# The row of maxima in gated cross-attention: one row at partition 64 becomes 64 equal rows at partition 0

## What was changed

The rows of `qb` and `kb` trade places and the single row becomes 64 rows. Maxima now fill rows 0 to 63 of `qb`, against rows of -1/64 in `kb` (64 products of -1/64 and the same maximum add up to minus the maximum); query highs and key lows move to rows 64 to 127. Line 310 therefore contracts over 128 rows. GpSimd's copy of the first batch of query highs gets two waits.

```diff
--- before.py
+++ after.py
@@ -100,9 +100,9 @@
         tg = sb("tg", [P, 2])
 
         qa = sb("qa", [P, H, P], F16)
-        qb = sb("qb", [OW, H, P], F16)
+        qb = sb("qb", [P, H, P], F16)
         ka = sb("ka", [P, J], F16)
-        kb = sb("kb", [OW, J], F16)
+        kb = sb("kb", [P, J], F16)
         vm = sb("vm", [P, JT, VW], F16)
         v32 = sb("v32", [P, CT, OW])
         mx = sb("mx", [P, H], F16)
@@ -194,7 +194,7 @@
             for i in range(1, len(QBATCH)):
                 hs = slice(2 * QBATCH[i][0], 2 * QBATCH[i][1])
                 sp.wait_ge(qh_ready, i + 1)
-                sp.dma_start(qb[0:DH, hs, :], qa[0:DH, hs, :]).then_inc(qb_copied[i - 1], 16)
+                sp.dma_start(qb[DH:P, hs, :], qa[0:DH, hs, :]).then_inc(qb_copied[i - 1], 16)
             sp.dma_start(wof2[:, :, :], wof2_d.rearrange("p (k d) -> p k d", d=DIM)).then_inc(ld_o, 16)
             sp.dma_start(wgus[:, :], wgus_d).then_inc(ld_g, 16)
             sp.dma_start(wd[:, :, :], wd_d.rearrange("p (k d) -> p k d", d=DIM)).then_inc(ld_d, 16)
@@ -225,7 +225,9 @@
 
             a, b = QBATCH[0]
             pool.wait_ge(qh_ready, 1)
-            nc.gpsimd.tensor_copy(qb[0:DH, 2 * a:2 * b, :], qa[0:DH, 2 * a:2 * b, :]).then_inc(qb_ready, 1)
+            pool.wait_ge(consts, 9)
+            nc.gpsimd.tensor_copy(qb[DH:P, 2 * a:2 * b, :], qa[0:DH, 2 * a:2 * b, :]).then_inc(qb_ready, 1)
+            pool.wait_ge(qb_ready, 1)
 
             for n in range(SPLIT):
                 if n not in DVE_LOWS:
@@ -492,7 +494,7 @@
 
             def row_of_maxima(u):
                 act.wait_ge(crow_done, u + 1)
-                nc.scalar.activation(qb[DH:OW, 2 * u:2 * u + 2, :], bC[0:1, 0:2 * P].rearrange("p (h q) -> p h q", h=2),
+                nc.scalar.activation(qb[0:DH, 2 * u:2 * u + 2, :], bC[0:DH, 0:2 * P].rearrange("p (h q) -> p h q", h=2),
                                      ACT.Copy).then_inc(crow_ready, 1)
 
             def output_transposed(u):
@@ -604,7 +606,7 @@
                 return done[0]
 
 
-            nc.vector.memset(kb[DH:OW, :], -1.0)
+            nc.vector.memset(kb[0:DH, :], -1.0 / DH)
             nc.vector.memset(sel[:, E:E + 1], 1e-20)
 
 
@@ -686,7 +688,7 @@
 
             query_lows(0)
             dve.wait_ge(ka_ready, 1)
-            nc.vector.tensor_tensor(kb[0:DH, :], b_k[0:DH, :], ka[0:DH, :], ALU.subtract).then_inc(kb_ready, 1)
+            nc.vector.tensor_tensor(kb[DH:P, :], b_k[DH:P, :], ka[DH:P, :], ALU.subtract).then_inc(kb_ready, 1)
             maxima(0)
             dve.wait_ge(vh_ready, 1)
             nc.vector.tensor_tensor(vm[:, :, OW:VW], b_v[:, 0:JT * DH].rearrange("p (t d) -> p t d", d=DH), vm[:, :, 0:DH],
```

## The program it belongs to

```python
def xattn(x, context, ln_g, ln_b, cln_g, cln_b, Wq, Wkv, Wo, Wff1, Wff2):   # 16 heads of 64, one key/value head
    xn, cn = layer_norm(x, ln_g, ln_b), layer_norm(context, cln_g, cln_b)
    q = (xn @ Wq).reshape(b, n, 16, 64).transpose(0, 2, 1, 3) * 64 ** -0.5
    kv = cn @ Wkv
    k, v = kv[..., :64], kv[..., 64:]
    sim = jnp.einsum('bhid,bjd->bhij', q, k)
    attn = jax.nn.softmax(sim, axis=-1)
    out = jnp.einsum('bhij,bjd->bhid', attn, v)
    out = out.transpose(0, 2, 1, 3).reshape(b, n, 1024) @ Wo
    h, gate = split(xn @ Wff1)
    return out + jax.nn.silu(gate) * h @ Wff2

x = x + tanh(g_xattn) * xattn(layernorm(x), ctx, ...)
x = x + tanh(g_ffn) * moe(layernorm(x), ...)       # sigmoid router, groups, top 4 of 8, a shared expert
```

## Where the time went without the edit

| | |
|---|---|
| time, median of 3 runs | 52.47 us (52.21 to 52.61) |
| the profiled execution's own time | 52.4 us |
| its span, slowest core | 50.6 us (cores 49.7 to 50.6) |
| granted TensorE clock, by core | 0.987 to 1.000 |
| TensorE busy | 43.7 us (86%) |
| ScalarE busy | 37.0 us (73%) |
| VectorE busy | 30.5 us (60%) |
| GpSimd busy | 19.0 us (38%) |

### Its profile

One profiled execution on the slowest core, in us unless ns is written; L12 is line 12 of the kernel. 1 busy time (PEld: TensorE's weight loads), 2 busy tenths in 40 slices (PEclk: granted clock), 3 DMA queues, 4 the chain that ended last, 5 costly groups with the idle time before them and its releaser, 6 DMA issues.

```text
span 50.6 us, 1158 instructions; the slowest of 8 cores (49.7 to 50.6 us)
## 1 busy us (share of the span) xinstructions
PE 43.7 (86%) x417; PEld 30.2 (60%) x417; DVE 30.5 (60%) x85; ACT 37.0 (73%) x83; POOL 19.0 (38%) x30
## 2 busy tenths in 40 slices
PE   2999968989998999698998989999999699939900
PEld 0333246968585959294958679898994364306700
DVE  2124864499899999945758497183215437896220
ACT  0643295999999999999999999997930599906000
POOL 4800000400007596989797989908000000220000
PEclk9999999999999999999999999999999999999997
DMA  0469330380033779892000000000000000000001
GB/s 0 118 180 210 126 123 0 84 330 0 0 78 78 78 228 249 309 370 92 11 0 6 13 0 0 6 13 0 0 0 0 0 0 0 0 0 0 0 0 52
DMA packets 1685, 3.49 MB, mean 69 GB/s; under 512 B 208, under 2 KB 1040, under 8 KB 1680
## 3 DMA queue, kind: packets, MB, share of 16 engines
q1 hardware_dynamic: 1392, 3.25, 23.0%
q10 hardware_dynamic: 288, 0.17, 1.1%
HBM read 3.16 MB, written 0.07 MB: 64 GB/s over the span
## 4 chain that ended last, share of the span: by engine, by line
ACT 37%; PE 29%; DMA 13%; issue 9%; DVE 6%; SPq 2%; DVEq 0%
PE ps L245 15%; DMA wq<-in_wq 13%; ACT p L507 12%; ACT ph L509 7%; ACT qb L495 5%; ACT qa L490 4%; ACT L543 3%; PE ps L310 2%; PE ps L342 2%; PE ps L347 2%; ACT oT L500 2%; PE ps L349 2%; PE ps L345 2%; SPq L188 2%; PE ps L462 2%
## 5 line engine op out<-in xcount | busy, mean ns | idle before, releaser
L235 POOL TENSOR_TENSOR pl<-p,ph 128x512 f16<-128x512 f32 x14 | 16.1, 1156 | 9.1 <-ACT ph L509 9.1
L669 DVE TENSOR_REDUCE mx<-ps 128x2 f16<-128x1024 f32 x8 | 9.8, 1224 | 1.6 <-PE ps L245 1.5
L507 ACT ACTIVATE p<-ps 128x512 f32<-128x512 f32 x16 | 9.7, 607 | 0.2
L245 PE MATMUL ps<-warm 128*16 128x512 f16 x28 | 8.8, 476 | 0.9 <-POOL warm L210 0.9
L509 ACT ACTIVATE ph<-ps 128x512 f16<-128x512 f32 x15 | 9.1, 608 | 0.0
L310 PE MATMUL ps<-qb,kb 65*128 65x256 f16 x32 | 6.1, 271 | 1.1 <-ACT qb L495 1.1
L347 PE MATMUL ps<-vm,ph 128*128 128x64 f16 x60 | 6.4, 195 | 0.0
L345 PE MATMUL ps<-vm,ph 128*128 128x65 f16 x60 | 6.3, 193 | 0.0
L349 PE MATMUL ps<-vm,pl 128*128 128x65 f16 x60 | 6.3, 192 | 0.0
L245 PEld LDWEIGHTS ps<-warm 128*16 128x16 f16 x28 | 2.7, 106 | 5.9 <-issue 3.5
L299 PE MATMUL ps<-qa,ka 128*128 128x256 f16 x32 | 6.1, 272 | 0.0
(11 more groups left out here) (118 smaller groups left out, 79.3 us busy)
## 6 DMA issues: line engine op xcount, KB each, us to landing
wof<-in_wof SPq DMA_DIRECT2D x1, 768.0 KB, 7.1
wgus<-in_wgus SPq DMA_DIRECT2D x1, 580.0 KB, 8.9
wq<-in_wq SPq DMA_DIRECT2D x1, 512.0 KB, 6.3
wf<-in_wf SPq DMA_DIRECT2D x1, 512.0 KB, 3.8
cs<-in_ctx SPq DMA_DIRECT2D x2, 128.0 KB, 3.4
wd<-in_wd SPq DMA_DIRECT2D x1, 256.0 KB, 7.6
qb<-qa SPq DMA_DIRECT2D x2, 96.0 KB, 2.1
pars<-in_par ACTq DMA_DIRECT2D x1, 103.0 KB, 4.2
```

Source lines behind the costliest of these rows:

```text
L235: nc.gpsimd.tensor_tensor(pl[:, n % PSLOTS, :], p32[:, n % PSLOTS, :], ph[:, n % PSLOTS, :], ALU.subtract).then_inc(pl_ready, 1)
L245: return nc.tensor.matmul(o, l, r, start=start, stop=stop)
L507: last = nc.scalar.activation(p32[:, n % PSLOTS, :], bank_of(n), ACT.Exp, scale=SM_SCALE)
L669: nc.vector.tensor_reduce(mx[:, hs], bM, AX_X, ALU.max).then_inc(mx_ready, 1)
```

## Forecast, written ahead of the run

ScalarE was taken to bound the kernel from 12 to 29 us and TensorE to set the pace from 32 to 37 us. 52.47 us plus 0.0 to 0.06 gave 52.5 us, range 52.1 to 52.9.

## Timing with the edit

The kernel now needs 3.2% less time.

The change made the kernel faster: the ratio of its time to the time of before is 0.968 (95% interval 0.959 to 0.977), 50.7 us where 52.5 us stood. In three of the changed kernel's four timed executions some cores ran at a granted clock of 0.85 to 0.86 and the time was 54.0 to 54.1 us, and one of the four of the kernel before took 54.3 us; the comparison leaves these four out, so one execution of the changed kernel stands against three, and no run here shows what lowered that clock. The profiled execution took 50.71 us, with a span of 48.9 us (cores 48.6 to 48.9, before 49.7 to 50.6) and a granted clock of 1.000 on every core.

What follows compares the result with a forecast made beforehand.

Steps and rivals of the forecast that it cites:

- What bounds the stretch: From 12 to 29 us ScalarE bounds, busy 4.90 of 5 us from 22 to 27; eight row copies stand on the chain.
- The price of the copy on ScalarE: ScalarE's copy of the maxima, 64 rows for one: 380 ns against 372, at most 0.06 us over eight, no gain from dropping the shift.
- The contraction over 128 rows: TensorE's second pass, line 310, 128 rows instead of 65: 0.0 us, as line 299 takes 272 ns against 271.
- The work off the path: Constant-row memset (0.48 us) hides before VectorE's wait until 3.51 us; GpSimd copy, key lows and DMA copies keep their sizes.
- The strongest way to slower: 64 more active rows in 32 matmuls lower the granted clock: 1.27 us more, 53.7 us; slower by over 1% given 0.08.

## Looking back

### Why the prediction was wrong

The forecast was no change, 52.5 us in a range of 52.1 to 52.9; the kernel became 3.2% faster.

**The main cause.** The copy of the maxima now reads at partition 0 and writes at partition 0, as the exponentials around it do, and so ScalarE overlaps it with them on both sides. With the copy written at partition 64 it did not: the copy started about 24 ns behind the end of the exponential, and the next exponential 24 ns behind the end of the copy. In a unit in mid-attention the three starts span 1.05 us before and 0.78 us after, 0.27 us less. From the third unit on every unit is 0.22 to 0.31 us shorter, and the eighth copy starts 1.58 us earlier, of 1.7 us by which the span shrank. With only the place of the source put back out of line (64 rows read at partition 64, written at 0) the ratio to the kernel before was 1.002; with only the destination out of line (read at 0, written at 64) it was 1.001; with one row instead of 64, read and written at 0, it was 0.972, the same gain within the intervals.

**What bounds the stretch: right.** The prediction had ScalarE as the bound between 12 and 29 us, with the copies on the path that sets the end. It was, which is why 0.2 to 0.3 us saved in a unit came through. It counted all eight copies on that path; the chain of waits of before has seven, and the eighth, at 31.59 us, comes after the chain has gone over to TensorE at 29.45 us.

**The price of the copy on ScalarE: the step that failed.** The prediction took the change in a copy's cost from recorded durations (372 ns for one row, 380 ns for a similar copy of 64 rows), so it put at most 0.06 us more on the path for all eight, found nothing to save and wrote that there was "no gain from dropping the shift to partition 64". The duration did go the way it said, up to 390 ns, and yet from the third unit on each unit became 0.22 to 0.31 us shorter. What an instruction costs a busy engine is the time from start to start. For the exponentials, recorded at 600 ns, that was 0.49 us already, so neighbours overlapped by 0.1 us; for the copy it was 0.40 us with a duration of 0.37, so there was no overlap to be seen on either side.

The hint stood in the trace of before. The chain of waits of that kernel lists ScalarE's copies of the query highs into `qa`; they come in pairs that write at partition 0, and the second of a pair reads at partition 64 (start us, duration us):

```profile
12.41 0.49 ACT qa L490
12.92 0.37 ACT qb L495
13.32 0.48 ACT qa L490
13.81 0.49 ACT qa L490
14.33 0.60 ACT p L507
14.92 0.49 ACT ph L509
```

The first five rows follow each other without overlap: 12.41 + 0.49 = 12.90, then 12.92, and so on up to the exponential at 14.33. Each of these steps goes between two instructions that differ in the partition at which they read or write. The chain cuts a piece short where the one ahead still runs, and only the last row is cut: 0.49 us of an instruction that the timeline has at 0.59, started at 14.82. Both instructions of that pair read and write at partition 0.

The Trainium skill, page "ScalarE: Activation LUTs", section "What ACT_TABLE_LOAD costs", says that back-to-back ACTIVATEs overlap by about 93 ns. The runs agree where both start at the same partitions (92 to 95 ns behind a one-row copy at partition 0, 96 to 143 ns at the copies of the changed kernel that nothing else held up). Where they do not, there was no overlap, and the measurement decides.

**The contraction over 128 rows: right.** The second pass over the scores took 271 ns a matmul before, with 65 rows, and 271 after. With 64 rows and 128 contracted but the copy out of line, the time did not move.

**The work off the path: right.** The memset of 64 constant rows took 0.48 us like that of one row, and VectorE still waited until 3.44 us for the context.

**The strongest way to slower, a lower granted clock from the fuller rows: no run ties it to the rows.** The granted clock was 1.000 on all eight cores of the profiled execution. Two kernels that also copy 64 rows and contract over 128, but read or write them out of line, were timed ten times each, and every core had 0.986 to 1.000.

**Where the rest went.** A gain of 0.27 us on each of eight copies would be 2.2 us; 1.7 us came. The copies of the first three units gained only behind themselves: the first stands behind a copy that reads at partition 64, and the next two started some 0.1 us behind the end of their forerunner, right behind TensorE's product for their row. And TensorE is now as full as ScalarE: from 18 to 34 us it is busy 15.85 of 16 us, where it was 14.88, so a shorter ScalarE alone should bring less from here on; that was not tried.

**What stays open.** That equality with the neighbour decides, and not a start at partition 0 as such, rests on one pair: a copy read at 64 and written at 0, behind another of that kind, overlapped by 74 to 99 ns on eight cores. A pair that both write at partition 64 was not tried, nor were start partitions of 32.

### What to carry to other kernels

Price an instruction on a saturated engine by the distance from its start to the next start, and look at which pairs of neighbours overlap in the timeline before comparing durations. On ScalarE, give a small copy between large instructions the start partitions of those neighbours, source and destination both; if a layout needs a row at another partition, swap the layout so that the frequent small copy is the one in line. The number of rows was of no matter here: one row at partition 0 brought the gain as 64 did.

### What the runs showed of the hardware that was not expected

ScalarE let two ACTIVATE instructions overlap by about 0.1 us when both read from the same start partition, both wrote to the same one and the second had nothing else to wait for. It started the second 11 to 26 ns behind the first's end when either place differed: among neighbours at 0, a source at 64, or a destination at 64 with the source at 0, 64 or 96. A copy of one row that read and wrote at partition 64, without any move between partitions, did not overlap either (ratio 1.002). The number of active partitions did not decide: at partition 0 the next instruction started 92 to 95 ns ahead of the end of a one-row copy, 96 to 136 ns ahead of the end of a copy of 64 rows, and in the kernel before, one exponential over 128 partitions started 102 to 156 ns ahead of the end of another.
